# Table lookups of a graph network by one-hot matmul: two float32r parts instead of three bf16 parts

## The edit

Both tables are kept as two float32r parts, each of 4 bytes: ScalarE writes the first as a copy of the table, and VectorE writes the rest, the table less that part. A lookup has 4 x 2 = 8 matmuls. The one-hot (`low_hot`) is written as float32r instead of bf16 from the same f16 keys. To make room, the rows of the bias matmuls are stored once and read with a broadcast, the buffers of the first layer's lookup change places, and in the lists the scaled rows pass through four node buffers, in four DMAs each way instead of one in and two out.

```diff
-        b1_parts = sb("b1_parts", [96, len(VEC), 8, D], BF16)
+        b1_parts = sb("b1_parts", [96, len(VEC), D], BF16)
-        x_parts = ...("sender_x_parts", [P, 3, KEYS // P, TOPS * X_DIM], BF16)
+        x_parts = ...("sender_x_parts", [P, 2, KEYS // P, TOPS * X_DIM], F32R)
-        parts_of = lambda mlp: b1_parts[:, VEC.index(mlp), :, :].rearrange("p j d -> p (j d)")
+        parts_of = lambda mlp: b1_parts[:, VEC.index(mlp), :].rearrange("p (j d) -> p j d", j=1).broadcast_to([96, 8, D])
...
# lists
-                for k, q in enumerate(half_cols):
+                for k, q in enumerate(part_cols):
                     sp.wait_ge(rows_ok, k + 1)
-                    sp.dma_start(xg_d...[:, q, :], hx[0:NHI, q, :]).then_inc(rows_out, 16)
+                    sp.dma_start(xg_d...[:, q, :], hx[k][0:NHI, :, :]).then_inc(rows_out, 16)
...
-                for i in range(3):
-                    for half in range(2):
-                        if i:
-                            act.wait_ge(part_left, 2 * i - 1 + half)
-                        nc.scalar.activation(x_parts[:, i, ...], halves_of[half]..., ACT.Copy).then_inc(part_cut, 1)
+                for half in range(2):
+                    nc.scalar.activation(x_parts[:, 0, ...], halves_of[half]..., ACT.Copy).then_inc(part_cut, 1)
...
-                    v.tensor_tensor(left, left, x_parts[:, i, ...], ALU.subtract).then_inc(part_left, 1)
+                    v.tensor_tensor(x_parts[:, 1, ...], halves_of[half]..., x_parts[:, 0, ...].bitcast(F32), ALU.subtract).then_inc(part_left, 1)
...
# first layer
-        low_hot = [buf["was"][:, KEYS // 2 * k:KEYS // 2 * k + KEYS // 2].bitcast(BF16) for k in range(2)]
+        low_hot = many(2, "low_hot", [P, KEYS], F32R)
-        of_top = sb("of_top", [P, TOPS, X_DIM])
+        of_top = buf["was"][:, 0:TOPS * X_DIM].rearrange("p (h d) -> p h d", d=X_DIM)
...
# first layer, looked step and node work
-                    nc.tensor.matmul(y[:, :], one_bf[:, :], b1_parts[:, :], start=True, stop=False)
+                    nc.tensor.matmul(y[:, :].rearrange("p (j d) -> p j d", d=D), one_bf[:, :], b1_parts, start=True, stop=False)
...
# first layer and looked step
                     for c in range(KEYS // P):
-                        for k in range(3):
+                        for k in range(2):
                             ins = nc.tensor.matmul(x_ps[:, 0:TOPS * X_DIM], low_hot[n.half][:, P * c:P * c + P], x_parts[:, k, c, :],
-                                                   start=c == 0 and k == 0, stop=c == KEYS // P - 1 and k == 2)
+                                                   start=c == 0 and k == 0, stop=c == KEYS // P - 1 and k == 1)
...
# looked step
-        low_hot = many(2, "low_hot", [P, KEYS], BF16)
+        low_hot = many(2, "low_hot", [P, KEYS], F32R)
```

More of the change, by code:

```diff
@@ L12 @@
 F16 = mybir.dt.float16
+F32R = mybir.dt.float32r
 I32 = mybir.dt.int32
@@ L489, in gnn_kernel @@
         gr = ring.enter_context(nc.sbuf_tensor("gather_ring", [P, RING, PER, X_DIM], F32))
-        x_parts = ring.enter_context(nc.sbuf_tensor("sender_x_parts", [P, 3, KEYS // P, TOPS * X_DIM], BF16))
-        edge_lists(nc, src_d, dst_d, base_d, local_d, key_d, x_parts, digit_d, xh_d, xg_d, base_sb, deg, row_f, row_bf, part_f, ident, count_sb, agg,
+        x_parts = ring.enter_context(nc.sbuf_tensor("sender_x_parts", [P, 2, KEYS // P, TOPS * X_DIM], F32R))
+        edge_lists(buf, nc, src_d, dst_d, base_d, local_d, key_d, x_parts, digit_d, xh_d, xg_d, base_sb, deg, row_f, row_bf, part_f, ident, count_sb, agg,
                    idx_all, loc_all, gr, g_in, edge_attr, attr_d, s_at, weight_parts)
@@ L722, in _, with edge_lists @@
                         place(t, False)
-def edge_lists(nc, src_d, dst_d, base_d, local_d, key_d, x_parts, digit_d, xh_d, xg_d, base_sb, deg, row_f, row_bf, part_f, ident, count_sb, agg, idx_all, loc_all,
+def edge_lists(buf, nc, src_d, dst_d, base_d, local_d, key_d, x_parts, digit_d, xh_d, xg_d, base_sb, deg, row_f, row_bf, part_f, ident, count_sb, agg, idx_all, loc_all,
                gr, g_in, edge_attr, attr_d, s_at, weight_parts):
@@ L754, in edge_lists @@
         high_c = sb("high_c", [P, LIST_BLOCKS, P], BF16)
-        hx = x_parts[:, :, :, :].rearrange("p k c m -> p (k c m)")[:, 0:2 * P * X_DIM].bitcast(F32).rearrange("p (q d) -> p q d", d=X_DIM)
+        hx = [b.rearrange("p (q d) -> p q d", d=X_DIM) for b in (
+            buf["sq"][:, :, :].rearrange("p k d -> p (k d)"), buf["t"][:, :, :, :].rearrange("p i q d -> p (i q d)"), buf["new"][:, :], buf["h"][:, :])]
         rs, left = sb("rs", [P, P]), sb("left", [P, P])
@@ L778, in edge_lists @@
         bc_in = [sem(f"bc_in{i}") for i in range(3)]
-        half_cols = [slice(P // 2 * k, P // 2 * k + P // 2) for k in range(2)]
+        part_cols = [slice(P // 4 * k, P // 4 * k + P // 4) for k in range(4)]
         per_block = BLOCK_E // ROUND
@@ L792, in _ @@
                         pool.wait_ge(lists_ok, LIST_BLOCKS + 1)
-                        pool.wait_ge(rows_out, 32)
+                        pool.wait_ge(rows_out, 64)
                     gather_sender_x(pool, n, gr, idx_all, xh_d if n < EARLY else xg_d, g_in)
@@ L836, in _ @@
                     store(k - 1)
-                sp.dma_start(hx[0:NHI, :, :], xh_d.rearrange("(p q) c -> p q c", q=P)).then_inc(hx_in, 16)
+                for part, q in zip(hx, part_cols):
+                    sp.dma_start(part[0:NHI, :, :], xh_d.rearrange("(p q) c -> p q c", q=P)[:, q, :]).then_inc(hx_in, 16)
                 blocks = load_count(sp, count_sb, "blocks")
@@ L846, in _ @@
                     spread(r)
-                for k, q in enumerate(half_cols):
+                for k, q in enumerate(part_cols):
                     sp.wait_ge(rows_ok, k + 1)
-                    sp.dma_start(xg_d.rearrange("(p q) c -> p q c", q=P)[:, q, :], hx[0:NHI, q, :]).then_inc(rows_out, 16)
+                    sp.dma_start(xg_d.rearrange("(p q) c -> p q c", q=P)[:, q, :], hx[k][0:NHI, :, :]).then_inc(rows_out, 16)
                 for r in range(3, EARLY):
@@ L853, in _ @@
                 held(sp, passed)
-                sp.wait_ge(rows_out, 32)
+                sp.wait_ge(rows_out, 64)
             @block.scalar
@@ L898, in _ @@
                 act.wait_ge(stage_ok, 1)
-                act.wait_ge(rows_out, 32)
+                act.wait_ge(rows_out, 64)
                 whole = N_TABLE // KEYS
@@ L907, in _ @@
                 act.wait_ge(table_in, 16 * (KEYS // P + N_TABLE % KEYS // P))
-                for i in range(3):
-                    for half in range(2):
-                        if i:
-                            act.wait_ge(part_left, 2 * i - 1 + half)
-                        nc.scalar.activation(x_parts[:, i, 2 * half:2 * half + 2, :].rearrange("p c m -> p (c m)"),
-                                             halves_of[half].rearrange("p c h d -> p (c h d)"), ACT.Copy).then_inc(part_cut, 1)
+                for half in range(2):
+                    nc.scalar.activation(x_parts[:, 0, 2 * half:2 * half + 2, :].rearrange("p c m -> p (c m)"),
+                                         halves_of[half].rearrange("p c h d -> p (c h d)"), ACT.Copy).then_inc(part_cut, 1)
             @block.vector
@@ L983, in _ @@
                 dve.wait_ge(inverse_ok, 1)
[L984 to L987, removed]
+                dve.wait_ge(hx_in, 64)
+                for part, q in zip(hx, part_cols):
+                    v.tensor_tensor(part[0:NHI, :, :], part[0:NHI, :, :], rs[0:NHI, q].rearrange("p (r j) -> p r j", j=1).broadcast_to(
+                        [NHI, P // 4, X_DIM]), ALU.mult).then_inc(rows_ok, 1)
                 k = [0]
@@ L1019, in pick, with rest_of_table @@
                     ins.then_inc(picked_ok, 1)
[L1021 to L1024, removed]
+                def rest_of_table(half):
+                    dve.wait_ge(part_cut, half + 1)
+                    v.tensor_tensor(x_parts[:, 1, 2 * half:2 * half + 2, :].rearrange("p c m -> p (c m)"),
+                                    halves_of[half].rearrange("p c h d -> p (c h d)"),
+                                    x_parts[:, 0, 2 * half:2 * half + 2, :].rearrange("p c m -> p (c m)").bitcast(F32),
                                     ALU.subtract).then_inc(part_left, 1)
@@ L1040, in _ @@
                 dve.wait_ge(lo_step, 2)
-                cuts = {EARLY - 13: (0, 0), EARLY - 12: (0, 1), EARLY - 9: (1, 0), EARLY - 8: (1, 1)}
+                cuts = {EARLY - 9: 0, EARLY - 8: 1}
                 hot(0)
@@ L1047, in _ @@
                     if r in cuts:
-                        rest_of_table(*cuts[r])
+                        rest_of_table(cuts[r])
                     if r % per_block == 2 and r > per_block:
@@ L1264, in pe_second @@
         wait_u(pe, self.h_ok, u)
-        self.nc.tensor.matmul(self.n_ps[:, :], self.one_bf[:, :], self.b1, start=True, stop=False)
```

(29 more changed lines are left out.)

## What the kernel has to compute

```python
h = relu(layernorm(x))                                    # [12500, 16]
x = x + scatter_add(dst, (h * out_deg**-0.5)[src]) * in_deg**-0.5
h = relu(layernorm(x))
n = ln(mlp(h))                                            # node encoder, 64 wide
e = ln(mlp(edge_attr_8))                                  # edge encoder, 64 wide
for s in range(2):
    e = e + ln(mlp([e, n[src], n[dst]]))                  # edge step
    n = n + ln(mlp([n, segment_sum(e, dst)]))             # node step
out = x + mlp(n)
# mlp(a) = silu(a @ w0 + b0) @ w1 + b1
```

## Baseline

| what | value |
|---|---|
| time, median of 3 runs | 11221.33 us (11219.52 to 11222.27) |
| the profiled execution | 11209.49 us, span 11207.5 us, mean granted clock 0.906 |
| busy over the span | PE 78%, DVE 65%, ACT 51%, POOL 73% |
| 640 to 3740 us, first layer | PE 2618.1, DVE 2568.0, ACT 1709.4, POOL 2210.3 us busy of 3100 |
| 3970 to 7250 us, looked step | PE 3061.7, DVE 2537.0, ACT 1995.9, POOL 2445.2 us busy of 3280 |
| granted clock | 1.00 in the first layer up to 1600 us, 0.91 from 2400 to 3560 us, 0.98 in the looked step, 0.83 in the edge step |
| VectorE's waits for TensorE in the node work of the first layer | n_t 24.0 us (13 times), n_din 22.9 (13), n_stage 14.6 (26) |
| VectorE's waits for a finished lookup in the first layer | 15.9 us (25 times) |

### One profiled run, no edit

The page is one execution under the profiler, slowest core; times in us unless marked ns, Lnnn a source line. Parts: engine busy times, 40 slices in busy tenths (PEclk is TensorE's granted clock), DMA queues, the critical chain, the costliest instruction groups (busy, mean ns, idle before and its releaser), DMA issues. The chain is left out here.

```text
span 11207.5 us, 224754 instructions
## 1 busy us (share of the span) xinstructions
PE 8729.5 (78%) x62478; PEld 6429.6 (57%) x62478; DVE 7229.7 (65%) x17466; ACT 5696.6 (51%) x10105; POOL 8193.0 (73%) x8631
## 2 busy tenths in 40 slices
PE   5778888888888799999999999866666666666666
PEld 4667777666666566666666666544444444444444
DVE  9988888877777677777777777633333333333333
ACT  0146666555555466666666666544444444444444
POOL 6767777777775377777777777677777777777776
PEclk8789999999999899999999999888888888888887
DMA  2322222222222344444444444422222223333332
GB/s 75 62 45 53 53 52 53 54 53 53 53 53 51 75 109 109 108 110 109 109 118 118 118 117 118 106 69 70 69 69 69 69 69 72 72 72 71 72 72 58
DMA packets 1434291, 870.65 MB, mean 78 GB/s; under 512 B 972607, under 2 KB 1126224, under 8 KB 1432749
## 3 DMA queue, kind: packets, MB, share of 16 engines
q1 hardware_dynamic: 1016370, 595.89, 19.4%
q0 software_dynamic: 275392, 215.29, 12.3%
q10 hardware_dynamic: 141744, 50.91, 1.9%
HBM read 628.49 MB, written 248.64 MB: 78 GB/s over the span
## 5 line engine op out<-in xcount | busy, mean ns | idle before, releaser
L2512 POOL DMA_INDIRECT edge_blk_g<-sender_part,idx_all x3128 | 2952.4, 944 | 1007.5 <-issue 953.0
L2100 POOL DMA_INDIRECT edge_blk_g<-sender_part,idx_all x2741 | 2590.4, 945 | 1050.1 <-issue 830.6
L169 POOL DMA_INDIRECT gather_ring<-sender_x,idx_all x2422 | 2290.3, 946 | 776.2 <-issue 773.1
L2566 PE MATMUL edge_blk_hps<-ident,edge_blk_g 128*128 128x128 f32 x3128 | 616.8, 358 | 1426.3 <-DMA edge_blk_g<-sender_part,idx_all 1426.3
L2566 PEld LDWEIGHTS edge_blk_hps<-ident,edge_blk_g 128*128 128x128 f32 x3128 | 518.8, 251 | 1750.8 <-DMA edge_blk_g<-sender_part,idx_all 1750.8
L2654 DVE SCALAR_TENSOR_TENSOR agg<-edge_blk_aggps,vecs,agg 64x64 f32 x782 | 221.4, 283 | 1697.3 <-PE edge_blk_aggps L2528 1640.3
L2596 ACT ACTIVATE edge_blk_h<-edge_blk_hps,vecs 128x512 f32<-128x512 f32 x391 | 268.6, 687 | 1579.7 <-PE edge_blk_hps L2566 1579.7
L1731 ACT ACT_TABLE_LOAD x782 | 1003.3, 1283 | 33.0 <-PEq L96 19.0
L2582 ACT ACT_TABLE_LOAD x782 | 1003.3, 1283 | 30.1 <-ACTq L1166 16.2
L1655 PE MATMUL fl_aggps<-fl_ohb,fl_gx 128*96 128x64 f32 x6256 | 664.5, 264 | 454.3 <-DVE fl_ohb L1791 452.5
L2212 ACT ACT_TABLE_LOAD x782 | 1003.3, 1283 | 14.0
(11 more groups left out here) (350 smaller groups left out, 19598.6 us busy)
## 6 DMA issues: line engine op xcount, KB each, us to landing
edge_blk_e<-edge_state SPq DMA_DIRECT2D x782, 256.0 KB
edge_state<-fl_e SPq DMA_DIRECT2D x391, 256.0 KB
edge_blk_dlb<-local_dst SPq DMA_DIRECT2D x1564, 64.0 KB
edge_state<-edge_blk_new SPq DMA_DIRECT2D x391, 256.0 KB
edge_blk_g<-sender_part,idx_all POOLq DMA_INDIRECT x5869
gather_ring<-sender_x,idx_all POOLq DMA_INDIRECT x2422
edge_blk_win<-receiver_part SPq DMA_DIRECT2D x1564, 16.0 KB
fl_attr<-attr_slots SPq DMA_DIRECT2D x391, 32.0 KB
```

The lines of the kernel that those rows point to most:

```text
L169: pool.indirect_dma_start(out=gr[:, n % RING, ring_place(j), :], out_offset=None, in_=table, in_offset=bass.IndirectOffsetOnAxis(ap=idx_al ...
L2100: pool.indirect_dma_start(out=g[n % QUAD][:, i, 64 * c:64 * c + 64], out_offset=None, in_=ps_d, in_offset=bass.IndirectOffsetOnAxis(ap=idx ...
L2512: pool.indirect_dma_start(out=g[n % QUAD][:, i, 64 * c:64 * c + 64], out_offset=None, in_=ps_d, in_offset=bass.IndirectOffsetOnAxis(ap=idx ...
L2566: ins = nc.tensor.matmul(h_ps[n.half][:, P * i:P * i + P], g[n.b][:, i, :], ident[:, :], start=False, stop=i == TILES - 1)
```

## Forecast, written ahead of the run

It took VectorE to limit the first layer and GpSimd the looked step. 50 us of wider one-hots against 40 us gained in late rounds made about +10 us: 11,235 us, range 11,165 to 11,370.

## Measured

New time over old: 0.9969, so close to no change.

The kernel after takes 11182.36 us (median of 8 runs, 11178.58 to 11191.53), the kernel before 11218.42 us beside it (8 runs). The ratio is 0.9969, with a 95% interval of 0.9959 to 0.9978: 36 us faster, where I had forecast 11,235 us.

The account below looks back on a forecast made before the run.

Parts of the forecast that it names:

- the wider one-hot lies on the path: First layer: VectorE's one-hot with twice the bytes out costs 0.13 us a round, 50 us over 391 rounds, all on the path.
- A lookup of 1.46 us: First layer: if a float32r matmul costs what a bf16 one does, 0.18 us, a lookup falls from 2.19 to 1.46 us.
- float32r running at the rate of float32: Eight matmuls would take 6.6 us, TensorE would bind both stages, time about 13,600 us; one chance in ten.
- The late rounds win 40 us: Last 192 rounds of the first layer: some 90 VectorE waits for TensorE, up to 0.7 us each, shrink; 40 us gained.
- Nothing from the looked step: Looked step: GpSimd's gathers set the pace, so a shorter lookup only lengthens TensorE's wait for gathered rows; no gain.
- The clock: Plain rounds of the first layer: more TensorE idling could bring more falls to the lower clock, 1.2 us a round each.

## Afterwards

### Why the prediction was wrong

The main cause of the measured 36 us is the shorter lookup, at the places where TensorE had fallen behind: in the rounds of the first layer that also carry node work (the late rounds), and in the last rounds of the looked step. Cutting the old bf16 lookup from 12 to 8 matmuls, and nothing else, made the kernel 0.21% faster (ratio 0.9979, 0.9970 to 0.9988). Putting 12 matmuls back into the changed kernel made it 0.30% slower than before (1.0030, 1.0018 to 1.0042). The whole change measured 0.9969 (0.9959 to 0.9978). Of the 28.8 us between the profiled spans, 15.4 lie in the first layer, 7.0 in the looked step, 5.2 ahead of the first layer's rounds and 1.2 in the edge step.

- **The step that failed: the wider one-hot lies on the path.** I reckoned that VectorE limits the first layer, that its one-hot for the lookup grows by 0.13 us a round, and that 391 such pieces, 50 us, lengthen the run and eat the 40 us that the lookup wins. The size was right: four instructions went from 0.73 to 0.85 us. The place was wrong. VectorE writes this one-hot between two of its other instructions: the one-hot of the receivers, which releases TensorE's sums, and the add, which waits for these sums. There VectorE had 0.53 us to spare in a plain round (one without node work), and the wait fell to 0.39 us. With one comparison more at this place, which delays the next instruction by 0.16 us, 174 plain rounds took 3.7 us longer and the late rounds no longer at all (rounds 190 to 368: 1533.7 instead of 1535.1 us); behind the add the same comparison cost 31.5 us in the plain rounds, and the whole run became 0.39% longer (1.0039, 1.0024 to 1.0055). That VectorE limits a plain round is thus true, but only of what it does outside that wait; inside it, TensorE's sums (1.57 us) set the end. Whether the wide one-hot costs something in the late rounds once the lookup is short was not tried by itself. The Trainium skill, "VectorE: DVE Perf Modes", section "What auto-detection actually checks", says that the engine takes its widest mode only if every tensor is 16-bit and, besides, a single source and the destination lie in SBUF, and a two-port mode if only the second holds. The growth from 0.73 to 0.85 us for the 32-bit destination agrees in its direction.
- **A lookup of 1.46 us.** Mis-sized: it took 1.69 to 1.70 us. Eight bf16 matmuls took 1.52 us and twelve 2.19, so each adds 0.17 us; eight float32r matmuls took 1.70 and twelve 2.42, so each adds 0.18. So 0.06 us of the miss comes from dividing 2.19 us by 12, which spread a fixed part of some 0.2 us over the matmuls, and the rest from float32r, with which eight matmuls take 0.18 us longer than with bf16. I had given one chance in ten to float32r running at the rate of float32, which would have made a lookup 6.6 us long; that did not come.
- **The late rounds win 40 us.** I had estimated this from some 90 waits of VectorE for TensorE's later work. The mechanism was right, the size too large. Rounds 190 to 368 became 11.7 us shorter and rounds 368 to 390 5.2 us; the whole first layer won 15.4 us. The waits for a finished lookup fell from 15.9 to 4.7 us and two of the node work's from 24.0 to 18.8 and from 14.6 to 8.9 us, but a third stayed (22.9 and 23.5 us), and the waits for the deviation of the layer norm fell only from 47.7 to 44.5 us. With the eight bf16 matmuls, 1.52 us a lookup and the narrow one-hot, the same rounds won 26.6 and 5.9 us.
- **A number that came out by luck.** If the one-hot cost nothing, the 40 us alone would have given about 11,180 us, and the kernel took 11,182. But the late rounds won only 17 us of it; part of the rest came from the looked step and from the lists, to which I had given nothing.
- **Nothing from the looked step.** I had put this stage at nothing because GpSimd's gathers set its pace. They are indeed not faster: from the first to the last gather it is 3424.6 us before and 3426.7 us after. But in its late rounds TensorE had fallen behind GpSimd, and the stage ends only when the work behind the last gather is done. In the kernel before, TensorE reached its last gathered rows 15.4 us after the last gather was issued, and in the changed kernel 4.7 us, and GpSimd's gap at the next barrier fell from 54.5 to 45.5 us. With a lookup of 2.42 us instead, this stage became 28.5 us longer than before, so it had almost no room left.
- **The clock.** I gave falls of TensorE's clock a part of the upper range, at 1.2 us each, and they cost less. These lines give, for the plain rounds of the first layer, the window and its length, the busy times and counts of TensorE's matmuls, its weight loads, VectorE, ScalarE and GpSimd, and the granted clock (the column before the last two), for the kernel before, after, with eight bf16 matmuls and with twelve float32r matmuls, in this order:

```profile
765.00:1995.00 1230.00, 1070.65 (x8703) 883.08 (x8702) 1090.76 (x2787) 754.96 (x1220) 930.12 (x985) 1.00 0.29 53
```

```profile
758.00:1990.00 1232.00, 992.31 (x8004) 938.92 (x8004) 1115.50 (x2783) 753.68 (x1218) 932.31 (x984) 0.98 0.29 53
```

```profile
763.00:2002.00 1239.00, 999.29 (x8004) 838.61 (x8004) 1091.32 (x2787) 754.96 (x1219) 936.63 (x993) 0.96 0.29 53
```

```profile
757.00:1987.00 1230.00, 1095.97 (x8702) 1045.21 (x8701) 1114.70 (x2787) 755.13 (x1219) 931.43 (x979) 1.00 0.29 53
```

The clock falls where the lookup is shorter, and the stretch grows with it: 174 plain rounds took 1229.4 us at 1.00, 1232.7 at 0.98, 1238.6 at 0.96, and 1229.5 again at 1.00 with twelve matmuls and the wide one-hot. One such fall in the kernel after, from TensorE's timeline:

```profile
913.87 1.54 PE L1656 MATMUL fl_aggps<-fl_ohb,fl_gx 128*96 128x64 f32 x16 [1.60 <-DVE fl_ohb L1792]
...
915.78 3.02 PE L1667 MATMUL fl_xps<-sender_x_parts,fl_low_hot 128*128 128x400 f32 x8
```

From 915.5 to 918.8 us the granted clock is 0.50, the lower level of 1.2 GHz, and the lookup took 3.02 instead of 1.69 us. In the kernel after 14 of the 174 rounds hold such a fall; they took 7.52 us on average, the other 160 took 7.05 us, and all 174 before 7.07 us. So a fall cost 0.47 us, and the 14 of them 6.6 us, while the other rounds were a little shorter than before: the 3.3 us that the plain rounds lost go with the clock, and the wide one-hot alone cost nothing there. The Trainium skill, "TensorE: Matmul & The Clock Gate", section "What's actually happening", says that the gate goes by how busy TensorE has been recently. These four stretches agree in direction: the clock stayed at 1.00 where TensorE was busy for 1070.65 and 1095.97 us, and fell where it was busy for 992.31 and 999.29 us.

What stays open: the 5.2 us that the changed kernel is ahead at the first round of the first layer come with four copies and two subtractions fewer for its table, with the other way of the rows through the lists and with narrower copies of the bias rows; these were not tried apart. With 12 matmuls put back into the changed kernel this lead stays (612.2 us against 618.1 before), so it does not come from the number of matmuls. Between the spans (28.8 us) and the medians (36 us) lie 7 us, which the interval of 25 to 46 us allows.

### What to carry to other kernels

Before pricing a longer instruction on the limiting engine, look at which wait comes next on that engine: what stands ahead of a wait that ends late can hide in it up to the length of that wait, and the same instruction behind it delays all that follows; here, in 174 plain rounds, 3.7 us against 31.5 us. A stage paced by one engine still ends with the slowest of the others, so read how far these are behind when the pacing engine issues its last work; a gain there is small, but it is real. Shortening work of TensorE can cost some of its clock, so price the rest of its work in that stretch at the granted clock that the longer idle time leaves.

### What the runs showed of the hardware

A float32r matmul of 128 x 128 by 128 x 400 costs 0.18 us in a run of them, nearly the 0.17 us of a bf16 one, and not the 0.8 us that I had put to float32. TensorE's granted clock over 174 rounds of 7 us fell from 1.00 to 0.98 and 0.96 where its idle stretch ahead of the sums had only grown from 0.84 us to about 1.4 and 1.5 us a round: 14 and 28 of the 174 rounds held a stretch at the lower level, and the others ran at full clock. Four VectorE comparisons of 128 x 128 took 0.73 us from f16 to bf16 and 0.85 us from f16 to float32r.
